# Gathers moved ahead of an older scatter on GpSimd, two more PSUM banks at the end, and one more tile's statistics on ScalarE, in a vision layer with 16 experts

## The chip, the cores and the metric

The kernel runs on one core of a Trainium2 chip. The metric is the device time of one execution, in microseconds (us), as the median of several runs. Beside it stands one profiled execution, from which all rows below come. Engines are called PE (TensorE matmul) and PEld (its weight load), DVE (VectorE), ACT (ScalarE), POOL (GpSimd) and SP (SyncE, which issues DMAs only).

## The reference, cut to what matters

A batch of 32 images is cut into 36 patches each; with a class token that makes 37 x 32 = 1184 tokens of width 192. The layer norm of each patch (768 values), a projection, a second norm, a long convolution by Fourier products, and then 16 experts, of which each takes its own 148 best tokens:

```python
scores = sigmoid(x @ gate_weight.T)
capacity = ceil(n / E * TOP_K)                      # 148
topk_score, topk_ids = top_k(scores.T, capacity)
xg = x[topk_ids]                                    # the gather
gate = silu(einsum('ecd,efd->ecf', xg, Wg))
up = einsum('ecd,efd->ecf', xg, Wu)
out = einsum('ecf,edf->ecd', gate * up, Wd)
out = out * topk_score[..., None]
y = zeros((n, d)).at[topk_ids.reshape(-1)].add(out.reshape(-1, d))   # the scatter
return y + shared
```

## The kernel before

The tokens stand in 11 tiles of 112 rows. The program is written engine by engine, in five blocks, and each engine takes its instructions in the order in which they are written; semaphores (`wait_ge`, `then_inc`) are all that joins them.

**The patch statistics.** Mean and variance of each patch tile are computed by DVE for tiles 0 to 7 (`patch_stats`: two `bn_stats` of 384 columns for each tile, then an aggregate, L700 to L705) and by ACT for tiles 8 to 10 (`ACT_STATS = 8`; one pass for the mean, L560, and one for the sum of squares, L564). POOL makes 1/sqrt from them with a power instruction (`inv_std`, L409, and L442 with L444 for ACT's tiles) and raises `rs1` once for each of three groups of tiles (0 to 3, 4 to 7, 8 to 10). DVE waits for `rs1` in `embedded` (L729), once for each group. Between the first group and the second, DVE does the work of the convolution's coefficients (L782 to L807), which PE waits for at L1006.

**The experts.** PE runs one step for each expert e: the gate and up products (L1211 to L1224), with the transposes of the tokens of expert e+1 in their midst and at their end (L1193), and then the down product of expert e-1 (L1256 for its first 128 rows, L1265 for the other 20). ACT and DVE make the hidden rows between the two (L645, L936) and scale the outputs into `ob` (L659, L941, L944). The weights lie in a ring of two; SP asks for the gate and up weights of expert e+2 as soon as PE is through with those of e (L379), and for the down weights behind the down product (L382).

**POOL's DMAs.** A gather reads the 148 rows of one expert from the table `x3d` into one of two buffers `xg`, in two halves (L497); it waits for the transposes that free the buffer (`xg_T`) and for its index list (`idx_done`). The lists come in five groups; DVE reads the third (experts 6 to 9) at the end of its step 3. A scatter adds the 148 scaled rows of one expert to the output in HBM, in two halves (L506); it waits for `ob_done`, and for the scatter before to land (`scat`), since two experts can add to the same row. After the first gathers, the loop issues gather(e), then scatter(e-3).

**The banks at the end.** PSUM has eight banks. Down products write bank 5 (the 128 rows) and bank 7 (the rest), so each waits until DVE has read the one before (`ob_done`). Bank 4 holds the transposed tokens, bank 6 the index lists, which are finished by step 6. After the loop PE does down(14), the gate and up products of expert 15 in halves, and down(15).

Of the kernel before, what the change touches and what calls it, by code (L numbers as in the profile page):

```python
# [9 lines left out]
BF16 = mybir.dt.bfloat16  # L10
I32 = mybir.dt.int32
U32 = mybir.dt.uint32
ALU = mybir.AluOpType
ACT = mybir.ActivationFunctionType

P = 128
# [4 lines left out]
D = 192  # L21
# [13 lines left out]
E = 16  # L35
# [69 lines left out]

ACT_STATS = 8

# [66 lines left out]
def vit_kernel(nc, xT, xtok, W, lnw, tokc, ssmT, gwT, Wexp, Wsh, cf, ci, cw, out):  # L174
    ctx = ExitStack()
    with ctx:
# [47 lines left out]
        ssq = sb("ssq", [TP, NT])  # L224
        scrap = conv[0:TP, 2 * PD:2 * PD + 3 * PD // 2].bitcast(BF16).rearrange("p (t c) -> p t c", c=PD)
        nmu = sb("nmu", [TP, 3, NT])
# [84 lines left out]
        Jb = bank[6][:, 0:1]  # L311
        rest_ps = bank[7][:, 0:QD]

# [77 lines left out]
        def _(pool):  # L391
# [10 lines left out]
            def inv_std(k, a, b, ready, done, shift=True, whole=False):  # L402
# [7 lines left out]
                if not shift:  # L410
# [27 lines left out]
            g_.tensor_tensor(bp, bp, posr, ALU.add).then_inc(s["bp_done"], 1)  # L438
            inv_std(0, *GROUPS[1], "stats1", "rs1", shift=False)
            inv_std(1, *GROUPS[0], "mv2_done", "rs2")  # L440
            pool.wait_ge(s["ssq_done"], NT - ACT_STATS)
            own(g_.tensor_scalar(ve[:, 0, ACT_STATS:NT], ssq[:, ACT_STATS:NT], 1.0 / PD, EPS, ALU.mult, ALU.add))  # L442
            own.settle()
            g_.tensor_tensor(rs[:, 0, ACT_STATS:NT], ve[:, 0, ACT_STATS:NT], half[:, ACT_STATS:NT],  # L444
                             ALU.pow).then_inc(s["rs1"], 1)
            inv_std(1, *GROUPS[1], "mv2_done", "rs2")
# [53 lines left out]
            def scatter(e):  # L500

                if e:
                    pool.wait_ge(s["scat"], 32 * e)
                for hf, (_, n) in enumerate(PART):
                    pool.wait_ge(s["ob_done"], 2 * e + 1 + hf)
                    g_.indirect_dma_start(out=out_rows, out_offset=row_list(idn[0:n, e, hf:hf + 1]),  # L506
                                          in_=ob[0:n, e % 2, hf, :], in_offset=None,
                                          compute_op=ALU.add).then_inc(s["scat"], 16)
# [4 lines left out]
            gather(1)  # L513
            for e in range(2, E + 3):
                if e < E:
                    pool.wait_ge(s["idx_done"], list_of(e) + 1)
                    pool.wait_ge(s["xg_T"], e - 1)
                    gather(e)
                if e == 3:
                    pool.wait_ge(s["base_st"], 16 * 6)  # L520
                if e >= 3:
                    scatter(e - 3)

        @block.scalar
        def _(act):
# [27 lines left out]
            for h_, (a, b) in enumerate(SLOT_HALVES):  # L553
                act.wait_ge(s["frac_done"], h_ + 1)
                a_(VA[:, a:b, :], VA[:, a:b, :], ACT.Sin, scale=-TWO_PI).then_inc(s["sin_done"], 1)

            act.wait_ge(ld_xk[3], 16)
            act.wait_ge(ld_xk[4], 16)
# [94 lines left out]

            def copy_rest(e, k, last=0):


                act.wait_ge(s["o_done"], e + 1 + last)
                for i in range(4):
                    ins = a_(rest[:, k, i * QD:(i + 1) * QD], rest_ps[i * QG:i * QG + RC, :], ACT.Copy)  # L659
                ins.then_inc(s["rest_done"], 1)  # L660
# [16 lines left out]
            with act.Fori(3, E // 2 - 1) as i:  # L677
                step(i * 2 + 1, 1)
                step(i * 2 + 2, 0)
            copy_rest(E - 2, 0)  # L680
            silu(E - 1, 0)
# [4 lines left out]
        def _(dve):  # L686
# [87 lines left out]
            dve.wait_ge(ld_xk[2], 16)  # L774
            patch_stats(4, 8)
            fractions(1)
# [161 lines left out]

            def outputs(e, k):
                dve.wait_ge(s["o_done"], e + 1)  # L940
                v.tensor_tensor(ob[:, k, 0, :], bank[5][:, 0:D],  # L941
                                scs[:, bass.ds(e, 1), 0].to_broadcast([P, D]), ALU.mult).then_inc(s["ob_done"], 1)
                dve.wait_ge(s["rest_done"], e + 1)
                v.tensor_tensor(ob[0:RC, k, 1, :], rest[:, k, :],  # L944
                                scs[0:RC, bass.ds(e, 1), 1].to_broadcast([RC, D]), ALU.mult).then_inc(s["ob_done"], 1)
# [24 lines left out]
            dve.wait_ge(s["scat"], 32 * (E - 3))  # L970
            outputs(E - 2, 0)
            hidden(E - 1, 1, 0)
# [5 lines left out]
        def _(pe):  # L978
# [271 lines left out]

            def down_rows(k, a, b):

                for f in range(a, b):
                    for g in range(P // MG):
                        c = slice(g * MG, (g + 1) * MG)
                        mm = t_.matmul(bank[5][c, 0:D], hT[:, k, f, c], ring[:, k, WD + f * D:WD + (f + 1) * D],  # L1256
                                       start=(f == 0), stop=(f == FT - 1), skip_group_check=True)
                return mm

            def down_rest(k, a, b):  # L1260

                for f in range(a, b):
                    for g in range(4):
                        o = WD + f * D + g * QD
                        mm = t_.matmul(rest_ps[g * QG:g * QG + RC, :], hT[:, k, f, P:CAP],  # L1265
                                       ring[:, k, o:o + QD], start=(f == 0), stop=(f == FT - 1),
                                       skip_group_check=True)
                return mm
# [40 lines left out]
            pe.wait_ge(s["h_done"], 2 * E - 2)  # L1309
            pe.wait_ge(s["ob_done"], 2 * E - 4)  # L1310
            down(0, E - 2, 16 * (E // 2))
            pe.wait_ge(s["xgT_done"], E)
            pe.wait_ge(ld_gu[1], 16 * (E // 2))
            gate_up_half(1, 0)
# [74 lines left out]
```

## Time and profile before

| | us |
|---|---|
| median of 3 runs | 284.45 (284.28 to 284.68) |
| the profiled execution | 282.69 |
| its span, first to last instruction | 280.6 |
| PE busy | 234.4 (84%) |
| DVE busy | 143.2 (51%) |
| POOL busy | 135.3 (48%) |
| ACT busy | 96.9 (35%) |

The profile lists each instruction with its line in the kernel, its start and its duration, and in brackets the idle time just before it with what ended it. The chain of waits follows the work that ended last backwards, at each step to what released it. The stage of the experts begins at about 130 us and is 150 us long. Busy shares are means over stages of different kinds, and a busy POOL or PE need not be the one that is waited for. Matmuls overlap, so their durations add up to more than the time they take; distances between starts are what counts.

### The profile page before, as it was taken

To read this page: it belongs to the slowest core of one execution; us is meant where nothing else is said; L and a number is where in the kernel's file an instruction comes from. 1 tells how busy PE (TensorE), PEld (TensorE's weight loads), DVE (VectorE), ACT (ScalarE), POOL (GpSimd) and SP (SyncE) were. 2 spreads that over 40 slices of the span, in tenths; PEclk is the share of its full clock that TensorE was granted. 3 is DMA by queue.
4 is the path that set the end of the run, shared out by engine and by line. 5 is a ranking of instruction groups with operands and counts; after the bars stand their busy time and mean duration, and the time that the engine had idled before them with its cause. 6 is when DMAs were issued, how large, how long until landed. Compare 5 with 4: busy or idle time off the path is not lost.

```text
span 280.6 us, 7306 instructions
## 1 busy us (share of the span) xinstructions
PE 234.4 (84%) x3077; PEld 188.5 (67%) x3077; DVE 143.2 (51%) x359; ACT 96.9 (35%) x239; POOL 135.3 (48%) x148
## 2 busy tenths in 40 slices
PE   0499966398679998898899998999899999798950
PEld 0498966143344444887888897898788788787840
DVE  1698999999844888574454334323122121122210
ACT  2889842653365333001232222323133222133110
POOL 4321431558961345227416755366545675533641
PEclk9999995759999999799999999999999999999995
DMA  7999966000111000023467788676877677864411
GB/s 219 297 323 342 319 243 266 8 1 0 50 54 36 0 0 0 2 61 104 157 197 221 206 267 281 194 193 206 277 258 213 203 224 254 282 204 96 97 19 16
DMA packets 17554, 44.83 MB, mean 160 GB/s; under 512 B 3018, under 2 KB 11332, under 8 KB 15476
## 3 DMA queue, kind: packets, MB, share of 16 engines
q1 hardware_dynamic: 12468, 40.08, 41.6%
q0 software_dynamic: 4352, 3.64, 9.2%
q10 hardware_dynamic: 704, 0.67, 0.9%
q8 instruction: 24, 0.39, 0.6%
q14 instruction: 6, 0.05, 0.1%
HBM read 40.67 MB, written 3.71 MB: 158 GB/s over the span
## 4 chain that ended last, share of the span: by engine, by line
PE 38%; DMA 20%; DVE 15%; POOL 11%; issue 8%; ACT 4%; SPq 1%; POOLq 1%; DVEq 0%; ACTq 0%
DMA co<-x3d,idm 10%; PE bank L1256 7%; DMA ring<-in_xtok 6%; PE fw L1222 6%; POOL out L506 5%; PE fw L1211 3%; PE fw L1213 3%; DMA out<-co,idn 3%; PE fw L1101 2%; PE fw L1099 2%; PE bank L1193 2%; DVE RA L899 2%; PE fw L1100 2%; POOL co L497 2%; PE bank L1265 2%
## 5 line engine op out<-in xcount | busy, mean ns | idle before, releaser
L506 POOL DMA_INDIRECT out<-co,idn x32 | 48.5, 1515 | 54.3 <-DVE co L944 39.4
L936 DVE TENSOR_TENSOR conv<-conv,fw 128x444 f32<-128x444 f32 x32 | 19.8, 618 | 67.1 <-ACT conv L645 65.3
L497 POOL DMA_INDIRECT co<-x3d,idm x32 | 34.8, 1087 | 23.1 <-DVE scs L919 10.4
L645 ACT ACTIVATE conv<-fw 128x444 f32<-128x444 f32 x32 | 17.3, 541 | 69.0 <-PE fw L1224 65.0
L1211 PE MATMUL fw<-conv,ring 128*128 128x148 f32 x180 | 38.7, 296 | 1.3 <-DVE conv L936 0.8
L1213 PE MATMUL fw<-conv,ring 128*128 128x148 f32 x180 | 37.3, 289 | 0.0
L1256 PE MATMUL bank<-ring,conv 128*32 128x192 f32 x768 | 34.8, 328 | 1.5 <-issue 1.5
L409 POOL TENSOR_TENSOR rs<-ve,half 112x4 f32<-112x4 f32 (+3 forms) x14 | 15.8, 1132 | 31.4 <-DVE ve L721 17.3
L1211 PEld LDWEIGHTS fw<-conv,ring 128*128 128x128 f32 x180 | 28.2, 190 | 2.4 <-ACT conv L640 1.5
L1256 PEld LDWEIGHTS bank<-ring,conv 128*32 128x32 f32 x768 | 23.8, 110 | 6.9 <-issue 1.8
L1213 PEld LDWEIGHTS fw<-conv,ring 128*128 128x128 f32 x180 | 28.4, 190 | 0.0
L1222 PE MATMUL fw<-conv,ring 64*128 64x148 f32 x180 | 26.6, 295 | 0.0
L1224 PE MATMUL fw<-conv,ring 64*128 64x148 f32 x180 | 26.6, 295 | 0.0
L1222 PEld LDWEIGHTS fw<-conv,ring 64*128 64x128 f32 x180 | 23.3, 187 | 2.5 <-issue 2.5
L659 ACT ACTIVATE rest<-bank 20x48 f32<-20x48 f32 x64 | 13.0, 203 | 34.6 <-PE bank L1265 34.1
L1224 PEld LDWEIGHTS fw<-conv,ring 64*128 64x128 f32 x180 | 23.3, 187 | 0.0
L941 DVE TENSOR_TENSOR co<-bank,scs 128x192 f32<-128x192 f32 x16 | 5.7, 357 | 24.6 <-PE bank L1265 23.2
L475 POOL TENSOR_TENSOR RB<-conv 128x395 f32<-128x395 f32 (+1 forms) x9 | 9.2, 1025 | 18.6 <-ACT conv L622 18.6
L994 PE MATMUL fw<-big,RA 128*112 128x192 f32 x96 | 16.1, 328 | 0.6 <-DMA RA<-in_xT 0.5
L994 PEld LDWEIGHTS fw<-big,RA 128*112 128x112 f32 x96 | 15.5, 177 | 1.3 <-DMA RA<-in_xT 1.3
L1022 PE MATMUL fw<-u,dft 112*112 112x384 f32 (+1 forms) x24 | 11.7, 624 | 5.3 <-issue 4.6
L571 ACT ACTIVATE u<-h,nm,rs 112x192 f32<-112x192 f32 x22 | 10.6, 537 | 14.1 <-POOL nm L415 14.1
(193 smaller groups left out, 428.9 us busy)
## 6 DMA issues: line engine op xcount, KB each, us to landing
ring<-in_Wexp SPq DMA_DIRECT2D x16, 1152.0 KB, 6.4
ring<-in_Wexp SPq DMA_DIRECT2D x16, 576.0 KB, 5.1
RA<-in_xT SPq DMA_DIRECT2D x2, 1344.0 KB, 16.0
ring<-in_xtok SPq DMA_DIRECT2D x2, 672.0 KB, 8.8
ring<-in_xtok SPq DMA_DIRECT2D x1, 1344.0 KB, 18.1
RA<-in_xT SPq DMA_DIRECT2D x1, 1008.0 KB, 19.9
wsh<-in_Wsh SPq DMA_DIRECT2D x1, 864.0 KB, 16.0
x3d<-u SPq DMA_DIRECT2D x5, 168.0 KB, 2.1
```

Of the source, the lines that this page charges most:

```text
L409: ins = g_.tensor_tensor(rs[:, k, a:b], ve[:, k, a:b], half[:, a:b], ALU.pow)
L497: g_.indirect_dma_start(out=xg[0:n, e % 2, hf, :], out_offset=None, in_=x3d, in_offset=row_list(idm[0:n, e, hf:hf + 1])).then_inc(gath[e % ...
L506: g_.indirect_dma_start(out=out_rows, out_offset=row_list(idn[0:n, e, hf:hf + 1]), in_=ob[0:n, e % 2, hf, :], in_offset=None, compute_op=A ...
L645: a_(sg[:, hf, :], bank[2 * hf][:, 0:3 * CAP], ACT.Silu).then_inc(s["silu_done"], 1)
L659: ins = a_(rest[:, k, i * QD:(i + 1) * QD], rest_ps[i * QG:i * QG + RC, :], ACT.Copy)
L936: v.tensor_tensor(hT[:, k, 3 * hf:3 * hf + 3, :].rearrange("p f c -> p (f c)"), sg[:, hf, :], bank[2 * hf + 1][:, 0:3 * CAP], ALU.mult).th ...
L994: mm = t_.matmul(Zb(t), xT_sb[:, c, t * TP:(t + 1) * TP], Wc[:, c, :], start=(c == 0), stop=(c == KC - 1))
L1211: t_.matmul(G[:, c], w[:, WG + a:WG + a + P], xgT[:, k, 0, :], start=(f % 3 == 0), stop=False, skip_group_check=True)
L1213: t_.matmul(U[:, c], w[:, WU + a:WU + a + P], xgT[:, k, 1, :], start=(f % 3 == 0), stop=False, skip_group_check=True)
L1222: t_.matmul(G[:, c], w[D2:P, a:a + P], xgT[D2:P, k, 1, :], start=False, stop=(f % 3 == 2), skip_group_check=True)
L1224: mm = t_.matmul(U[:, c], w[0:D2, a:a + P], xgT[0:D2, k, 0, :], start=False, stop=(f % 3 == 2), skip_group_check=True)
L1256: mm = t_.matmul(bank[5][c, 0:D], hT[:, k, f, c], ring[:, k, WD + f * D:WD + (f + 1) * D], start=(f == 0), stop=(f == FT - 1), skip_group_ ...
```

## The change

Three things are changed.

On POOL the loop runs one round longer and issues scatter(e-4) behind gather(e), not scatter(e-3).

At the end, down(14) writes bank 6 and bank 4 in place of 5 and 7. It no longer waits for `ob_done`; the wait for `xgT_done`, which says that the last transposed tokens have been copied out of bank 4, stands ahead of it now.

`ACT_STATS` is 7: tile 7 goes from DVE to ACT. POOL's power for tiles 4 to 7 is dropped, and one over columns 4 to 10 takes the place of it and of that for ACT's tiles; it comes after ACT's sums and raises `rs1` by 2. The power of the second norm's first group is moved ahead of it.

```diff
-ACT_STATS = 8
+ACT_STATS = 7
...
-            inv_std(0, *GROUPS[1], "stats1", "rs1", shift=False)
             inv_std(1, *GROUPS[0], "mv2_done", "rs2")
             pool.wait_ge(s["ssq_done"], NT - ACT_STATS)
             own(g_.tensor_scalar(ve[:, 0, ACT_STATS:NT], ssq[:, ACT_STATS:NT], 1.0 / PD, EPS, ALU.mult, ALU.add))
             own.settle()
-            g_.tensor_tensor(rs[:, 0, ACT_STATS:NT], ve[:, 0, ACT_STATS:NT], half[:, ACT_STATS:NT],
-                             ALU.pow).then_inc(s["rs1"], 1)
+            pool.wait_ge(s["stats1"], ACT_STATS)
+            g_.tensor_tensor(rs[:, 0, 4:NT], ve[:, 0, 4:NT], half[:, 4:NT], ALU.pow).then_inc(s["rs1"], 2)
...
-            for e in range(2, E + 3):
+            for e in range(2, E + 4):
...
-                if e == 3:
+                if e == 4:
                     pool.wait_ge(s["base_st"], 16 * 6)
-                if e >= 3:
-                    scatter(e - 3)
+                if e >= 4:
+                    scatter(e - 4)
...
+            act.wait_ge(ld_xk[2], 16)
             act.wait_ge(ld_xk[3], 16)
...
-            patch_stats(4, 8)
+            patch_stats(4, ACT_STATS)
...
             pe.wait_ge(s["h_done"], 2 * E - 2)
-            pe.wait_ge(s["ob_done"], 2 * E - 4)
-            down(0, E - 2, 16 * (E // 2))
             pe.wait_ge(s["xgT_done"], E)
+            pe.wait_ge(ld_wd[0], 16 * (E // 2))
+            down_rows(0, 0, FT, o=6)
+            down_rest(0, 0, FT, r=4).then_inc(s["o_done"], 1)
```

The readers of expert 14's down product, `copy_rest` on ACT and `outputs` on DVE, are given banks 4 and 6.

POOL's queue at the start of the expert stage, from gather(3) on, in the kernel before (`co<-x3d` is half a gather, `out<-co` half a scatter; scatter(0) is the one that waits for `base_st`):

```order
L497 DMA co<-x3d,idm 128x192 [waits xg_T,idx_done]
L497 DMA co<-x3d,idm 20x192
L506 DMA out<-co,idn 1184x192 [waits ob_done,base_st]
L506 DMA out<-co,idn 1184x192 [waits ob_done]
L497 DMA co<-x3d,idm 128x192 [waits xg_T,idx_done]
L497 DMA co<-x3d,idm 20x192
L506 DMA out<-co,idn 1184x192 [waits ob_done,scat]
```

And in the changed kernel, from gather(3) on as well:

```order
L495 DMA co<-x3d,idm 128x192 [waits xg_T,idx_done]
L495 DMA co<-x3d,idm 20x192
L495 DMA co<-x3d,idm 128x192 [waits xg_T,idx_done]
L495 DMA co<-x3d,idm 20x192
L504 DMA out<-co,idn 1184x192 [waits ob_done,base_st]
L504 DMA out<-co,idn 1184x192 [waits ob_done]
L495 DMA co<-x3d,idm 128x192 [waits xg_T,idx_done]
L495 DMA co<-x3d,idm 20x192
L504 DMA out<-co,idn 1184x192 [waits ob_done,scat]
```

Gather(4) has moved ahead of scatter(0), and so on for each pair behind it.

POOL's queue around the patch statistics in the kernel before (`rs` is the power's result, `ssq` ACT's sums of squares):

```order
L438 TENSOR_TENSOR tok<-tok 112x192 [waits ld_t]
L409 TENSOR_TENSOR rs<-ve,half 112x4 [waits stats1]
L409 TENSOR_TENSOR rs<-ve,half 112x4 [waits mv2_done]
L415 TENSOR_TENSOR nm<-nmu,rs 112x4 [waits p_own]
L442 TENSOR_SCALAR ve<-ssq 112x3 [waits ssq_done]
L444 TENSOR_TENSOR rs<-ve,half 112x3 [waits p_own]
```

And in the changed kernel:

```order
L437 TENSOR_TENSOR tok<-tok 112x192 [waits ld_t]
L408 TENSOR_TENSOR rs<-ve,half 112x4 [waits mv2_done]
L414 TENSOR_TENSOR nm<-nmu,rs 112x4 [waits p_own]
L440 TENSOR_SCALAR ve<-ssq 112x4 [waits ssq_done]
L443 TENSOR_TENSOR rs<-ve,half 112x7 [waits stats1,p_own]
```

The power that waited for `stats1` alone is gone, and its four columns stand in the last row, behind ACT's sums.

## Rows read from the trace of the kernel before

**Rows 1.** The page's chain of waits, shares of the span by line.

```profile
DMA co<-x3d,idm 10%; PE bank L1256 7%; DMA ring<-in_xtok 6%; PE fw L1222 6%; POOL out L506 5%; PE fw L1211 3%; PE fw L1213 3%; DMA out<-co,idn 3%; PE fw L1101 2%; PE fw L1099 2%; PE bank L1193 2%; DVE RA L899 2%; PE fw L1100 2%; POOL co L497 2%; PE bank L1265 2%
```

**Rows 2.** Waits from 130 us on: engine, line, releaser: total us, times, longest.

```profile
PEld bank L1193 <- DMA co<-x3d,idm: 6.2, 7, 1.7
```

**Rows 3.** PE's timeline: start, us, engine, line, operation, shapes, count [idle <-releaser].

```profile
145.67 0.52 PE L1211 MATMUL fw<-conv,ring 128*128 128x148 f32 x2
...
153.64 0.52 PE L1211 MATMUL fw<-conv,ring 128*128 128x148 f32 x2
...
189.93 0.52 PE L1211 MATMUL fw<-conv,ring 128*128 128x148 f32 x2
...
245.46 0.44 PE L1193 MATMUL bank<-cst,co 128*128 128x128 f32 x2 [1.47 <-DMA co<-x3d,idm]
...
250.36 0.52 PE L1211 MATMUL fw<-conv,ring 128*128 128x148 f32 x2
```

**Rows 4.** POOL's timeline, first scatter and second half of the gather behind it.

```profile
147.05 1.65 POOL L506 DMA_INDIRECT out<-co,idn  x1 [5.65 <-DVE co L944]
...
152.05 0.92 POOL L497 DMA_INDIRECT co<-x3d,idm  x1 [0.31 <-issue]
```

**Rows 5.** The chain of waits in order of time, one gather: start, us, what.

```profile
238.69 6.72 DMA co<-x3d,idm
```

**Rows 6.** Line L379, gate and up weights asked for by SP.

```profile
DMA to landing us min/median/max: 5.5/6.0/7.5
```

**Rows 7.** DVE's timeline, statistics and the work behind them.

```profile
22.25 3.78 DVE L700 BATCH_NORM_STATS2 st<-ring 112x6 f32<-112x384 f32 x8 [1.15 <-DMA ring<-in_xtok]
26.07 0.42 DVE L703 BATCH_NORM_AGGREGATE mv<-st 112x2 f32<-112x12 f32 x4
...
26.68 2.35 DVE L770 SCALAR_TENSOR_TENSOR RB<-RB 128x2112 f32<-128x2112 f32 x1
...
44.67 1.37 DVE L729 SCALAR_TENSOR_TENSOR h<-fw,rs,cbias 112x192 f32<-112x192 f32 x4
...
48.80 0.96 DVE L742 TENSOR_TENSOR h<-h,tok 112x768 f32<-112x768 f32 x1
```

**Rows 8.** ACT's timeline, first of three statistics tiles and the work after the third.

```profile
30.93 0.83 ACT L560 ACTIVATE conv<-ring 112x768 bf16<-112x768 f32 x1
...
36.17 1.85 ACT L571 ACTIVATE h<-h,nm,rs 112x192 f32<-112x192 f32 x4
```

**Rows 9.** POOL's timeline, the power instructions and the scaling ahead of one.

```profile
26.85 3.06 POOL L409 TENSOR_TENSOR rs<-ve,half 112x4 f32<-112x4 f32 x1 [8.83 <-DVE ve L705]
...
36.35 0.84 POOL L442 TENSOR_SCALAR ve<-ssq 112x3 f32<-112x3 f32 x1 [2.69 <-ACT conv L564]
37.28 1.84 POOL L444 TENSOR_TENSOR rs<-ve,half 112x3 f32<-112x3 f32 x1
47.98 1.65 POOL L409 TENSOR_TENSOR rs<-ve,half 112x4 f32<-112x4 f32 x1 [8.87 <-DVE ve L721]
```

**Rows 10.** PE's timeline, expert 14's down product.

```profile
259.93 2.16 PE L1256 MATMUL bank<-ring,conv 128*32 128x192 f32 x48 [1.50 <-issue]
```

**Rows 11.** POOL's timeline, first halves of the last three scatters.

```profile
259.80 1.57 POOL L506 DMA_INDIRECT out<-co,idn  x1 [4.61 <-DVE co L941]
...
265.18 1.57 POOL L506 DMA_INDIRECT out<-co,idn  x1 [2.11 <-DMA out<-co,idn]
...
271.68 1.74 POOL L506 DMA_INDIRECT out<-co,idn  x1 [3.23 <-DMA out<-co,idn]
```

**Rows 12.** The chain of waits in order of time, scatter(14) landing.

```profile
267.06 4.09 DMA out<-co,idn
```

**Rows 13.** DVE's timeline, first output rows of experts 13 and 15.

```profile
258.68 0.36 DVE L941 TENSOR_TENSOR co<-bank,scs 128x192 f32<-128x192 f32 x1 [1.83 <-PE bank L1265]
...
270.55 0.36 DVE L941 TENSOR_TENSOR co<-bank,scs 128x192 f32<-128x192 f32 x1 [1.37 <-PE bank L1256]
```

**Rows 14.** One expert step: start:end, length, busy us by engine, PEclk, DMA share, GB/s.

```profile
145.67:153.64 7.97, 7.97 (x156) 7.14 (x149) 3.61 (x6) 2.20 (x7) 5.01 (x4) 1.00 0.78 246
```

More of the change, by code:

```diff
@@ L224, in vit_kernel @@
         ssq = sb("ssq", [TP, NT])
-        scrap = conv[0:TP, 2 * PD:2 * PD + 3 * PD // 2].bitcast(BF16).rearrange("p (t c) -> p t c", c=PD)
+        scrap = conv[0:TP, 2 * PD:2 * PD + 2 * PD].bitcast(BF16).rearrange("p (t c) -> p t c", c=PD)
         nmu = sb("nmu", [TP, 3, NT])
@@ L311, in vit_kernel @@
         Jb = bank[6][:, 0:1]
-        rest_ps = bank[7][:, 0:QD]
         @block.sync
@@ L652, in _, with copy_rest @@
             gathered(1, 1)
-            def copy_rest(e, k, last=0):
+            def copy_rest(e, k, last=0, b=7):
                 act.wait_ge(s["o_done"], e + 1 + last)
                 for i in range(4):
-                    ins = a_(rest[:, k, i * QD:(i + 1) * QD], rest_ps[i * QG:i * QG + RC, :], ACT.Copy)
+                    ins = a_(rest[:, k, i * QD:(i + 1) * QD], bank[b][i * QG:i * QG + RC, 0:QD], ACT.Copy)
                 ins.then_inc(s["rest_done"], 1)
@@ L679, in _ @@
                 step(i * 2 + 2, 0)
-            copy_rest(E - 2, 0)
+            copy_rest(E - 2, 0, b=4)
             silu(E - 1, 0)
@@ L937, in hidden, with outputs @@
                                 bank[2 * hf + 1][:, 0:3 * CAP], ALU.mult).then_inc(s["h_done"], 1)
-            def outputs(e, k):
+            def outputs(e, k, b=5):
                 dve.wait_ge(s["o_done"], e + 1)
-                v.tensor_tensor(ob[:, k, 0, :], bank[5][:, 0:D],
+                v.tensor_tensor(ob[:, k, 0, :], bank[b][:, 0:D],
                                 scs[:, bass.ds(e, 1), 0].to_broadcast([P, D]), ALU.mult).then_inc(s["ob_done"], 1)
@@ L970, in _ @@
             dve.wait_ge(s["scat"], 32 * (E - 3))
-            outputs(E - 2, 0)
+            outputs(E - 2, 0, b=6)
             hidden(E - 1, 1, 0)
@@ L1249, in gate_up_half, with down_rows @@
                 mm.then_inc(s["gu_done"], 1)
-            def down_rows(k, a, b):
+            def down_rows(k, a, b, o=5):
                 for f in range(a, b):
@@ L1255, in down_rows, with down_rest @@
                         c = slice(g * MG, (g + 1) * MG)
-                        mm = t_.matmul(bank[5][c, 0:D], hT[:, k, f, c], ring[:, k, WD + f * D:WD + (f + 1) * D],
+                        mm = t_.matmul(bank[o][c, 0:D], hT[:, k, f, c], ring[:, k, WD + f * D:WD + (f + 1) * D],
                                        start=(f == 0), stop=(f == FT - 1), skip_group_check=True)
                 return mm
-            def down_rest(k, a, b):
+            def down_rest(k, a, b, r=7):
                 for f in range(a, b):
@@ L1264, in down_rest @@
                         o = WD + f * D + g * QD
-                        mm = t_.matmul(rest_ps[g * QG:g * QG + RC, :], hT[:, k, f, P:CAP],
+                        mm = t_.matmul(bank[r][g * QG:g * QG + RC, 0:QD], hT[:, k, f, P:CAP],
                                        ring[:, k, o:o + QD], start=(f == 0), stop=(f == FT - 1),
```

## The prediction

> **What bounds the kernel now.** I read the chain of waits first. Its largest entry is neither an engine nor the weights: 10% of the span is the DMA that gathers an expert's tokens, `co<-x3d` [rows 1]. So I went to the list of who waited for whom. TensorE's weight loads stood still for that gather 7 times, 6.2 us in all, the longest 1.7 us [rows 2]. The reader is to see that TensorE is the bound of the expert stage, except where a gather is late.
>
> TensorE's own timeline gives the size a second time. An undisturbed expert step (24 matmuls, two transposes, 24 matmuls, two transposes, then the down product of the expert before) is the distance from 145.67 to 153.64, 7.97 us. The seven steps from 189.93 to 250.36 should take 7 x 7.97 = 55.79 us and take 60.43, 4.64 us more [rows 3]. Of the 6.2 us of waits that leaves about 1.5 for steps 3 and 5, where the remaining two waits lie. The last wait before 250.36 is 1.47 us long and ends at 245.46 [rows 3].
>
> Why are the gathers late? GpSimd takes its DMAs in program order. Scatter(0) goes out at 147.05, as soon as VectorE has made its rows, and only behind it come the halves of gather(4), the second at 152.05 [rows 4]. The data of the worst gather then need 6.72 us, 238.69 to 245.41 [rows 5], and TensorE wants them in the middle of the next step. Call T(s) the end of the gate and up products of step s; T(2) is 151.0 (153.64 less the 2.6 us of a down product). The late gather's second half leaves at about T(s)+1, lands at up to T(s)+7.7, and is wanted at T(s) + 2.6 for the down product + 3.1 for the next 24 matmuls, T(s)+5.7.
>
> **Part 1, the order on GpSimd.** Nothing is added or removed: 32 gathers and 32 scatters stay, but gather(e+1) now stands ahead of scatter(e-3) instead of behind it. What it still waits for is the transposes that free its buffer, and they end at T(e-2). So at T(s) GpSimd now issues the gather of expert s+3, and before the gather of s+2: each is sent one step earlier. Its second half leaves at about T(s)+2, lands by T(s)+8.7 at the worst latency, and is wanted at T(s)+5.7+7.97 = T(s)+13.7. About 5 us are to spare, so all seven waits go: **-6.2 us**. The lower bound is the 4.64 us of the regular steps, should steps 3 and 5 keep theirs.
>
> What the move passes on GpSimd's queue: the scatter of step s, which has its rows at about T(s)+4, after the down product and VectorE's scaling. The gather's two issues are over by then, so the scatter leaves as before. Even a scatter some us late is hidden: VectorE waits for it only when it wants that output buffer back, two experts later. One place is different: gather(6) waits for an index list that VectorE reads at the end of step 3, so scatter(2) now stands behind that wait. It leaves some 3 us later, its buffer is wanted more than one step later, and the cost is nothing. The SyncE queue is unchanged.
>
> The weights for the step after next leave at T(s) too and land in 5.5 to 7.5 us [rows 6]; they are wanted at T(s) + 2.6 + 7.97 = T(s)+10.6, so they do not become the next late thing. The gathers met them at the same point of the step before.
>
> **Part 2, one tile's statistics.** VectorE loses two of the eight instructions that take 3.78 us from 22.25 (0.95) and one of the four aggregates that take 0.42 (0.1): 1.0 us [rows 7]. It is on the chain: the next instruction, 2.35 us at 26.68, follows at once and gates ScalarE's second sine, and VectorE then runs nearly without a pause until 44.67, where it takes the second group of tiles [rows 7]. That point comes at 43.65 if the new wait there is met.
>
> The new wait: the scale factors of tiles 4 to 7 now come with those of tiles 8 to 10, after ScalarE's share. ScalarE takes three tiles from 30.93 to 36.17, 1.75 us each [rows 8]. Started 1.0 earlier with four, it ends at 36.93. GpSimd's scaling of the sums took 0.84 us for three columns, 36.35 to 37.19, and the power 1.84 for three [rows 9]; now the first ends by about 38.05. The power over seven columns is not in the trace. From the nearest rows, 1.65 us for four columns at 47.98 makes 2.9, and the worst, 3.06 for four at 26.85, makes 5.4 [rows 9]. I take 3.5, near the 4.3 that 1.84 for three gives but with less of a fixed part in it: done at 41.5, at the worst at 43.4. Both are ahead of 43.65. Behind the longer wait on GpSimd stands only work that starts at 47.98, and the first group's factors were moved in front of it. ScalarE's normalising of the first group slips from 36.17 to 36.9 and is read by VectorE only beside the instruction of 48.80 [rows 7]. The first experts' weights are asked for 0.7 us later and are used some 90 us later. From 44.67 on I see only work that waits for this chain, and no fixed arrival, so the gain is carried to the experts: **-1.0 us**, between -1.1 and +1.1 (below).
>
> A rule speaks against this part. At 26.85 GpSimd's power began just after VectorE's instruction of 26.68 and took 3.06 us, ending 0.9 after that instruction's end: GpSimd was held up [rows 7, 9]. The Trainium skill (SBUF — State Buffer, Who interferes with whom) says that a VectorE instruction with two SBUF inputs and a GpSimd instruction that reads SBUF exclude each other, for the whole instruction of whichever began first. By that, a power that starts first would stop VectorE on the chain. The trace does not bear this half out: the power at 47.98 ran to 49.63 across VectorE's instruction of 48.80, which still took 0.96 us [rows 7, 9].
>
> **Part 3, two more banks.** Expert 14's down product no longer waits for expert 13's output to leave banks 5 and 7; that wait is 1.50 us, up to 259.93 [rows 10]. The wait that is moved ahead, for the copy of the last gathered tokens, is met before. But the end is set by the scatters, each of which waits for the one before to land: GpSimd starts scatter(13) at 259.80, (14) at 265.18 and (15) at 271.68 [rows 11]. Scatter(14) lands at 267.06 + 4.09 = 271.15 [rows 12]. Expert 15's rows are scaled by VectorE at 270.55 + 0.36 = 270.91, and GpSimd follows such an end by 0.76 us (258.68 + 0.36 to 259.80), at 271.67 [rows 11, 13]. So TensorE holds the last scatter by at most 0.5 us, and I take **-0.3**; bounds 0 and -0.5. The rest of the 1.5 us disappears in the wait for the landing.
>
> **The sum.** 6.2 + 1.0 + 0.3 = 7.5 us. The profiled execution took 282.69 us (a span of 280.6 and 2.09 around it), so it would take 275.2. The median of the runs shown is 284.45, 1.76 above it, and I carry the difference over: 284.45 - 7.5 = **276.9 us**.
>
> **The rivals.**
> A, the front gives nothing or costs. If the seven-column power holds VectorE up for its own length (4 columns cost 0.9 after the hold at 26.85, so seven some 1.6), or ends after 43.65, the 1.0 us becomes between 0 and a loss of 1.1 (1.6 waited less some 0.5 of overlap). The time is 284.45 - 6.5 = 278.0 to 279.1. For it: the hold at 26.85. Against it: the 0.96 us at 48.80. Chance 0.15. The rule of the Trainium skill that is named above (SBUF — State Buffer) would give this result if the power comes first.
> B, part of the gathers stay late. Should gather(6) still wait for its list, and the others be slowed as they now leave together with weights of a denser stage, half of the 6.2 us stays: 280.0. Against it: 5 us to spare. Chance 0.07.
> C, more is gained than the profile shows. If the 1.76 us by which the other runs are longer lie in the same gather waits, they go as well: 275.1. Nothing in one trace speaks for or against. Chance 0.15.
> D, slower: the weights become the bound. DMA engines are busy 0.78 of an undisturbed step [rows 14], and steps without waits leave less time for the same bytes. If the gate and up weights land later than T(s)+10.6, each of some 12 steps waits. To turn 7.5 us into a loss it takes more than 0.63 us per step, so landings over 11.2 us, against 7.5 for the slowest now [rows 6]; at 12 us the loss is 12 x 1.4 - 7.5 = 9.3, and the time 293.7. Against it: the undisturbed steps already run at that rate, with TensorE busy for all 7.97 us at the full granted clock [rows 14]. Chance 0.03.
>
> **How the numbers follow.** The forecast has 0.60, with its own range from 276.1 to 277.8. A 0.15, B 0.07, C 0.15, D 0.03. The range reaches down to C and up through A: 274.8 to 279.4, which leaves out D, B and the edges, under 0.2. About 0.2% (0.6 us) is what a measurement of this kernel can tell from no change. A, B and C are all faster by more; I leave 0.02 for mixtures that end within it and 0.03 for D.
>
> **What would show it.** In the profile after: no wait of TensorE for `co<-x3d` past the first step, experts 7 to 14 each 7.97 us apart, gather(4) ahead of the first scatter; six statistics instructions on VectorE's second group, and its second group of tiles at about 43.6; the power over seven columns ending before that; TensorE without a gap before expert 14's down product, and GpSimd still waiting for a landing before each of the last two scatters. I would be wrong if a step's length stays above 7.97 with another name in the wait, or if VectorE's instruction at 43.6 waits for GpSimd.

## The result, and the profile after

The changed kernel takes 276.41 us (median of 4 runs, 273.47 to 279.86), the kernel before 284.37 beside it (282.66 to 284.68): a ratio of 0.9698, 95% interval 0.9609 to 0.9786. The prediction was 276.9 us. The size came out, but not by the predicted steps alone: two steps failed, and what the first one left out sets the end in some executions and not in others. Ratios leave out runs that are over 1.5% above the fastest of their kernel; since here some of those are the kernel's own doing, I also count the runs above 278 us.

The profiled execution of the changed kernel is the longest of the four: 279.86 us, a span of 277.8. First the gathers: TensorE's timeline at the starts of steps and at expert 14's down product, then GpSimd's (start, us, engine, line, operation, shapes, count, and in brackets the idle time before it and its releaser). Lines stand one or two lower than in the kernel before.

```profile
145.66 0.52 PE L1210 MATMUL fw<-conv,ring 128*128 128x148 f32 x2
...
153.63 0.52 PE L1210 MATMUL fw<-conv,ring 128*128 128x148 f32 x2
...
188.29 0.52 PE L1210 MATMUL fw<-conv,ring 128*128 128x148 f32 x2
...
244.29 0.52 PE L1210 MATMUL fw<-conv,ring 128*128 128x148 f32 x2
...
252.15 2.14 PE L1255 MATMUL bank<-ring,conv 128*32 128x192 f32 x48
```

```profile
143.90 0.98 POOL L495 DMA_INDIRECT co<-x3d,idm  x1 [2.51 <-PE bank L1192]
...
147.04 1.65 POOL L504 DMA_INDIRECT out<-co,idn  x1 [0.37 <-DVE co L943]
...
164.74 1.04 POOL L495 DMA_INDIRECT co<-x3d,idm  x1 [6.44 <-DVE scs L918]
...
167.31 1.64 POOL L504 DMA_INDIRECT out<-co,idn  x1 [0.30 <-issue]
```

Seven steps from 188.29 to 244.29 take 56.00 us, where [rows 3] had 60.43, and no wait of TensorE for `co<-x3d` is left past the first transposes, where [rows 2] had seven. Gather(6) still waits 6.44 us for its index list, but TensorE does not wait for it: rival B did not come. Gather(4) leaves ahead of scatter(0) [rows 4], and TensorE comes to expert 14's down product at 252.15 without a gap, where [rows 10] had 1.50 us.

Yet the chain of waits, which is followed back from the work that ended last, has a new largest entry. The page's shares by engine and by line, then the list of who waited for whom (engine, line, releaser: total us, times, longest):

```profile
DMA 29%; PE 29%; issue 12%; POOL 12%; DVE 11%; ACT 2%; SPq 1%; POOLq 1%; DVEq 0%
DMA out<-co,idn 23%; POOL out L504 7%; DMA ring<-in_xtok 6%; PE fw L1021 3%; PE fw L1210 2%; PE fw L1100 2%; PE fw L1221 2%; PE fw L1098 2%; PE fw L1212 2%; PE fw L1099 2%; PE bank L1110 2%; PE bank L1255 2%; POOL co L495 1%; DVE RA L898 1%
```

```profile
POOL out L504 <- DMA out<-co,idn: 33.9, 13, 5.3
...
DVE co L940 <- DMA out<-co,idn: 6.6, 2, 4.2
```

In [rows 1] the gather was first with 10% and the scatter's landing had 3%. Now the landing has 23%. From scatter(2), which leaves at 167.31 behind gather(6)'s wait for its index list, each scatter starts late and holds up the next. Scatter(2) itself left at 164.11 in the kernel before; its second half, issued at 169.25, also takes 2.72 us to issue where others take 1.4. In the chain in order of time, landings (start, us; each of a scatter's second half) read like this:

```profile
178.58 5.89 DMA out<-co,idn
...
226.31 6.97 DMA out<-co,idn
...
251.75 6.26 DMA out<-co,idn
...
260.17 3.58 DMA out<-co,idn
```

In the kernel before, second halves landed in 2.7 to 4.1 us, with a median of 3.0 (both halves together: 3.7, at most 4.3). At the end TensorE, VectorE and GpSimd of the changed kernel stand like this:

```profile
261.42 1.18 PE L1255 MATMUL bank<-ring,conv 128*32 128x192 f32 x24
```

```profile
258.04 0.36 DVE L940 TENSOR_TENSOR co<-bank,scs 128x192 f32<-128x192 f32 x1 [4.16 <-DMA out<-co,idn]
...
263.77 0.36 DVE L940 TENSOR_TENSOR co<-bank,scs 128x192 f32<-128x192 f32 x1 [2.40 <-DMA out<-co,idn]
```

```profile
258.28 1.58 POOL L504 DMA_INDIRECT out<-co,idn  x1 [5.14 <-DMA out<-co,idn]
...
268.99 1.58 POOL L504 DMA_INDIRECT out<-co,idn  x1 [1.72 <-DMA out<-co,idn]
```

TensorE is through at 262.6, 7.8 us before its 270.4 in the kernel before, but scatter(15) leaves at 268.99, only 2.7 earlier than in [rows 11].

The front, on VectorE and GpSimd:

```profile
22.20 2.86 DVE L699 BATCH_NORM_STATS2 st<-ring 112x6 f32<-112x384 f32 x6 [1.18 <-DMA ring<-in_xtok]
...
25.62 2.35 DVE L769 SCALAR_TENSOR_TENSOR RB<-RB 128x2112 f32<-128x2112 f32 x1
...
43.28 1.36 DVE L728 SCALAR_TENSOR_TENSOR h<-fw,rs,cbias 112x192 f32<-112x192 f32 x4
...
47.40 0.96 DVE L741 TENSOR_TENSOR h<-h,tok 112x768 f32<-112x768 f32 x1
```

```profile
37.04 0.20 POOL L440 TENSOR_SCALAR ve<-ssq 112x4 f32<-112x4 f32 x1 [4.25 <-ACT conv L563]
37.38 1.68 POOL L443 TENSOR_TENSOR rs<-ve,half 112x7 f32<-112x7 f32 x1
46.58 1.65 POOL L408 TENSOR_TENSOR rs<-ve,half 112x4 f32<-112x4 f32 x1 [7.52 <-DVE ve L720]
```

VectorE takes its second group of tiles at 43.28, 1.39 us ahead of [rows 7]; the power over seven columns takes 1.68 us and ends at 39.06. But the two kernels' first transposes of gathered tokens start at 130.16 and 130.17 us: in this execution nothing of the 1.39 us is left by then.

### The profile page after: what moved, and what is told of

Read it like the earlier page. It is cut to its first block, busy times and chain, and to the rows that moved or that the text cites. A ratio compares the mean times of both kernels' runs of the same rounds, so it can differ in the third digit from the quotient of the medians.

```text
span 277.8 us, 7306 instructions
## 1 busy us (share of the span) xinstructions
PE 234.8 (85%) x3077; PEld 190.9 (69%) x3077; DVE 141.6 (51%) x356; ACT 98.6 (35%) x243; POOL 133.7 (48%) x147
## 4 chain that ended last, share of the span: by engine, by line
DMA 29%; PE 29%; issue 12%; POOL 12%; DVE 11%; ACT 2%; SPq 1%; POOLq 1%; DVEq 0%
DMA out<-co,idn 23%; POOL out L504 7%; DMA ring<-in_xtok 6%; PE fw L1021 3%; PE fw L1210 2%; PE fw L1100 2%; PE fw L1221 2%; PE fw L1098 2%; PE fw L1212 2%; PE fw L1099 2%; PE bank L1110 2%; PE bank L1255 2%; POOL co L495 1%; DVE RA L898 1%; DVE RB L795 1%
## 5 line engine op out<-in xcount | busy, mean ns | idle before, releaser
L504 POOL DMA_INDIRECT out<-co,idn x32 | 49.6, 1549 | 39.8 <-DMA out<-co,idn 33.9
L495 POOL DMA_INDIRECT co<-x3d,idm x32 | 35.7, 1116 | 33.4 <-DVE scs L918 17.5
L1255 PE MATMUL bank<-ring,conv 128*32 128x192 f32 x768 | 34.7, 328 | 0.0
L408 POOL TENSOR_TENSOR rs<-ve,half 112x4 f32<-112x4 f32 (+3 forms) x13 | 13.0, 1002 | 32.1 <-DVE ve L720 26.8
L1255 PEld LDWEIGHTS bank<-ring,conv 128*32 128x32 f32 x768 | 23.6, 110 | 5.5 <-issue 0.2
L1021 PE MATMUL fw<-u,dft 112*112 112x384 f32 (+1 forms) x24 | 12.4, 658 | 5.3 <-issue 4.5
L983 PE MATMUL bank<-Wr,vec 128*128 128x192 f32 (+1 forms) x24 | 6.4, 448 | 11.2 <-DMA Wr<-in_W 11.2
```

What stands on the lines that cost most here:

```text
L408: ins = g_.tensor_tensor(rs[:, k, a:b], ve[:, k, a:b], half[:, a:b], ALU.pow)
L495: g_.indirect_dma_start(out=xg[0:n, e % 2, hf, :], out_offset=None, in_=x3d, in_offset=row_list(idm[0:n, e, hf:hf + 1])).then_inc(gath[e % ...
L1021: mm = t_.matmul(fw[q % 2][0:TP, i, 0:(b - a) * D], dft[:, o:o + TP], x, start=True, stop=True)
L1255: mm = t_.matmul(bank[o][c, 0:D], hT[:, k, f, c], ring[:, k, WD + f * D:WD + (f + 1) * D], start=(f == 0), stop=(f == FT - 1), skip_group_ ...
```

## The experiments

Two things were open. Do the late scatters set the end (theory), or are their waits hidden, as the prediction had it (rival)? And is the gain of the front carried to the experts, or lost before? Each group of runs has the kernel before beside it on the same chip.

**Lists early.** The index lists of three groups are read one step sooner on ScalarE, VectorE and TensorE, so that gather(6), and scatter(2) behind it, need not wait.

```diff
-            step(2, 0)
-            step(3, 1, group=2)
-            step(4, 0)
-            step(5, 1, group=3)
-            step(6, 0, group=4)
+            step(2, 0, group=2)
+            step(3, 1)
+            step(4, 0, group=3)
+            step(5, 1, group=4)
+            step(6, 0)
```

The changed kernel again, on the same chip:

> The changed kernel once more, for a second profile and more times. Theory 1 (the scatters): in the changed kernel scatter(2) leaves some 3 us later, behind gather(6), which waits for its index list; from then on each scatter waits for the one before to land, because a late scatter meets the weights asked for at the end of each gate and up product and needs 5 to 7 us instead of 3 to 4. This chain, not TensorE, sets the end. Then the times spread by 2 us and more, as the landings do, around 276.4, and in the profile GpSimd's idle time before most scatters ends with a landing. Theory 2 (TensorE): TensorE's last product sets the end, as in the kernel before, and the waits for landings cost nothing; the times differ by the granted clock in the stretches before 125 us. Then TensorE's last product ends within 2 us of the last scatter's start, and the spread follows the clock.

With lists early:

> The changed kernel with the third, fourth and fifth index lists made and read one step earlier (steps 2, 4 and 5 in place of 3, 5 and 6), so that gather(6) finds its list ready and scatter(2) leaves as soon as its rows are made. Theory 1: the chain of scatters keeps up with TensorE, GpSimd waits for a landing only before the last two scatters, and the end follows TensorE: a span of about 272.5, 274.5 us, with a spread under 1 us. Theory 2: as the changed kernel, 276.4, with the same spread.

Measured: 273.95 us for the changed kernel (8 runs, 271.71 to 283.52, 3 above 278) and 274.05 with lists early (6 runs, 273.33 to 275.39), 285.38 for the kernel before; ratios 0.9624 (0.9560 to 0.9688) and 0.9663 (0.9607 to 0.9719). The waits of the kernel with lists early:

```profile
POOL out L504 <- DVE co L943: 14.1, 12, 2.5
POOL out L504 <- DVE co L940: 10.5, 4, 4.7
...
POOL out L504 <- DMA out<-co,idn: 1.7, 1, 1.7
```

Scatters leave as soon as VectorE has made their rows; the wait at gather(6)'s list is what starts the chain. The medians are equal, though, as theory 2 had it, and only the spread is smaller, 2.1 us and not under 1. The runs above 278 us are gone, but the changed kernel's second profile (278.74 us) shows that such a run need not have a late end. GpSimd waits 27.0 us for landings there, in 12 pieces, as theory 1 had it, and still scatter(15) leaves 1.3 us behind TensorE's end, as theory 2 had it.

**Two chains.** Odd experts' scatters go to a table of their own, so the output lacks them, and each scatter waits only for the one two before.

```diff
-                    pool.wait_ge(s["scat"], 32 * e)
+                    pool.wait_ge(scatp[e % 2], 32 * (e // 2))
...
-                    g_.indirect_dma_start(out=out_rows, ...
+                    g_.indirect_dma_start(out=(y3d if e % 2 else out_rows), ...
```

> The changed kernel in which the scatters of odd experts add to a table of their own in HBM, so that the output lacks them, and each scatter waits only for the landing of the one two before. The bytes, the instructions and their order on GpSimd stay. Theory 1: no scatter is held by a landing, and the end is TensorE's last product plus one scatter: TensorE's last product ends at 262.6 in the profile of the changed kernel, the last scatter would start at 263.9 and the span end 8.9 later, at 272.8, so 274.9 us. Theory 2: the same time as the changed kernel, 276.4.

273.72 us (271.40 to 277.49, none above 278), ratio 0.9624 (0.9555 to 0.9692), without a wait of GpSimd for a landing. By the median this is the changed kernel's time again, and below the 274.9 of theory 1. By the trace the lateness is gone: from scatter(5) on GpSimd waits for VectorE's rows, and scatter(15) leaves 1.3 us behind TensorE's end (264.03 and 262.77; theory 1 had 263.9 and 262.6).

**Light weights.** Why a late scatter stays late:

```diff
-                    sp.dma_start(ring[:, k, 0:WD], Wexp[bass.ds(e + 2, 1), :, 0:WD].rearrange(
+                    sp.dma_start(ring[:, k, 0:WD // 8], Wexp[bass.ds(e + 2, 1), :, 0:WD // 8].rearrange(
```

> The changed kernel, with the gate and up weights that SyncE asks for in the loop (experts 3 to 14) cut to an eighth of their columns; the products there use what is left in the ring from earlier experts, so the hidden rows of these experts are not the reference's. Theory W (the scatters that leave late land slowly because they share the DMA engines with these weights): the landing that GpSimd waits for falls from 5.3 to 7.0 us to about 3 to 4, the chain of scatters catches up within three or four experts, scatter(15) leaves at about 264, not 269, and the profiled span is about 273. Theory Q (they land slowly because they leave right behind a gather in the same queue): the landings stay at 5 to 7 us, the scatters stay 7.5 to 9 us apart with GpSimd waiting for landings some 12 times and 25 to 34 us in all, and the span stays at 276 to 278.

Here the hidden rows of experts 3 to 14 are not the reference's. 273.52 us (272.00 to 277.60), a span of 270.2. GpSimd's scatters (3), (4) and (5):

```profile
172.31 1.65 POOL L504 DMA_INDIRECT out<-co,idn  x1 [0.42 <-DMA out<-co,idn]
...
178.54 1.64 POOL L504 DMA_INDIRECT out<-co,idn  x1 [0.30 <-issue]
...
186.75 1.64 POOL L504 DMA_INDIRECT out<-co,idn  x1 [1.54 <-DVE co L943]
```

Scatter(2) was as late as ever, and by scatter(5) the queue waits for VectorE's rows again; 4.1 us of landing waits are left, two of the three at the end of the kernel. The scatters still stand right behind gathers here, and (3), (4) and (5) land 2.8 us after the start of their second halves, so it is the weights beside them that make them land slowly: theory W. The cut also makes the gathers' surroundings lighter, but TensorE's own time from the second group of transposes to its end is the same as with lists early (126.39 and 126.41 us).

**The parts apart.** The new order of gathers and scatters alone, the patch statistics alone, lists early without the statistics, order with banks, and order with early lists:

> The kernel before with the new order of gathers and scatters alone (scatter(e-4) behind gather(e)). Both theories: no wait of TensorE for a gather, 6.2 us gone from TensorE's path. Theory 1: the late chain of scatters gives part of it back at the end: 278 to 281 us with a spread over 2 us, and TensorE idle at the end for several us before the last scatter. Theory 2: 284.4 - 6.2 = 278.2, with a spread under 1 us.

> The kernel before with the fourth statistics tile on ScalarE and its seven-column power alone; order of gathers and banks as before. Theory F (the gain of the front is lost again before the experts, in the stretch from 60 to 120 us where the granted clock is low at times): VectorE takes its second group of tiles about 1.4 us earlier (43.3, not 44.67), but the transposes that end the front start within 0.3 us of 130.17, and the time is within 0.4 us of the kernel before. Theory G (the gain is carried and only the profiled execution hid it): they start about 1.0 to 1.4 us earlier, near 129, and the time is 1.0 to 1.4 us below the kernel before (ratio 0.995 to 0.9965).

> The changed kernel with the three index lists that are read inside the expert steps each read one step earlier, once more, beside the next kernel. Both theories: GpSimd waits for a landing at most twice in the loop, 1 to 3 us in all; time about 0.966 of the kernel before, with no run far above the others (a spread of some 2 to 3 us).

> The same kernel with the lists early, but the patch statistics as in the kernel before (three tiles on ScalarE, two powers). No chain of scatters can hide a difference here. Theory F: within 0.4 us of the kernel with the fourth tile on ScalarE. Theory G: 1.0 to 1.4 us slower than it (a ratio to the kernel before of about 0.971, against 0.966).

> The kernel before with the new order of gathers and scatters and the two banks; patch statistics as before, index lists where they were. In all runs so far the new order alone gave a ratio of 0.973, and order, banks and early lists together 0.964. Theory B (TensorE holds the end in most runs, so the bank wait of 1.5 us counts in full): the ratio is about 0.967 to 0.968, 1.5 us below the order alone. Theory L (the late scatters hold the end, so that banks are worth 0.3 us at most, as predicted): 0.972, and the difference comes with the early lists. In the profile both expect some 12 waits of GpSimd for a landing, and no wait of TensorE ahead of expert 14's down product.

> The kernel before with the new order of gathers and scatters, and the index lists of the third, fourth and fifth group each one step earlier; banks and statistics as before. Theory B: a ratio of about 0.971 to 0.973, since TensorE still waits 1.5 us ahead of expert 14's down product. Theory L: about 0.966, since no scatter is late. In the profile both expect at most two waits of GpSimd for a landing inside the loop.

Measured (the kernel before beside them: 285.38 for the first row and for the two above, 283.82 for the next three, 283.55 for the last two):

| kernel | median | runs | ratio |
|---|---|---|---|
| order alone | 276.27 | 274.94 to 280.67, 1 of 6 above 278 | 0.9732 (0.9670 to 0.9793) |
| statistics alone | 282.57 | 280.61 to 287.60 | 0.9948 (0.9913 to 0.9983) |
| all, lists early | 274.71 | 273.39 to 276.31, 0 of 6 | 0.9661 (0.9607 to 0.9715) |
| lists early, no statistics | 274.42 | 273.86 to 279.29, 1 of 7 | 0.9639 (0.9592 to 0.9686) |
| order and banks | 280.30 | 275.22 to 281.42, 5 of 6 | 0.9885 of the medians, no interval |
| order and lists early | 277.24 | 274.10 to 279.35, 3 of 6 | 0.9743 (0.9672 to 0.9815) |

The order alone lies below what either theory of its text had (278 us or more). Three runs with order and lists early lie above 278 us although no scatter in the loop is late in that kernel's profile, so a count of such runs does not single out the late chain; what makes these three long was not found.

Times vary by some us from the front. The traces take that out: I measure from the start of TensorE's second group of four transposes (136.28 in the kernel before) to the end of its last group of L1255 and to the start of scatter(15).

| kernel | second transposes | to TensorE's end | to scatter(15) |
|---|---|---|---|
| before | 136.28 | 134.13 | 135.40 |
| order alone | 135.97 | 128.15 | 129.42 |
| order and lists early | 135.87 | 128.08 | 129.35 |
| order, banks, lists early | 136.82 | 126.40 | 128.17 |
| all, lists early (first run) | 136.02 | 126.41 | 128.22 |
| order and banks | 137.24 | 126.50 | 132.77 |
| changed, first | 136.27 | 126.33 | 132.72 |
| changed, second | 139.93 | 126.45 | 127.77 |
| changed, third (below) | 133.57 | 126.56 | 132.86 |
| two chains | 136.46 | 126.31 | 127.56 |
| light weights | 133.57 | 126.39 | 127.65 |

So the order is worth 6.0 us, and the banks 1.2 where the scatters are on time (129.35 to 128.2): theory B was right about that. Its ratio for order and early lists, 0.971 to 0.973, lies within the measured interval (0.9672 to 0.9815), and theory L's 0.966 does not. The late chain costs some 4.5 us or nothing: order with banks and the changed kernel's first and third profiles end late, its second does not, and no profile does in which the lists are early, the landings are not waited for in turn, or the weights are light. The time of order and banks was foreseen by neither; its one profile has the late chain, and why 5 of its 6 runs lay above 278 us, and one of 6 with the order alone, is open.

What decides it stands at scatter(12). In the second run of the changed kernel GpSimd's queue and SyncE's (the second of the two transfers on L387 brings expert 15's down weights, and goes out at the row's end) were:

```profile
254.47 1.38 POOL L504 DMA_INDIRECT out<-co,idn  x1 [0.30 <-issue]
257.69 1.58 POOL L504 DMA_INDIRECT out<-co,idn  x1 [1.83 <-DVE co L943]
```

```profile
248.18 8.30 SPq L387 DMA_DIRECT2D ring<-in_Wexp  x2
```

And in the first:

```profile
251.75 1.39 POOL L504 DMA_INDIRECT out<-co,idn  x1 [0.30 <-issue]
258.28 1.58 POOL L504 DMA_INDIRECT out<-co,idn  x1 [5.14 <-DMA out<-co,idn]
```

```profile
244.42 8.45 SPq L387 DMA_DIRECT2D ring<-in_Wexp  x2
```

There the second half of scatter(12) is issued by 255.85, 0.6 us before the weights at 256.48, and the next scatter waits for its rows only. Here it is issued by 253.14, 0.3 behind the weights at 252.87, and lands 6.26 us after its start. The order alone has the first pattern (252.00 against 252.54); order with banks (254.40 against 254.08) and the changed kernel's third profile (250.46 against 250.23) have the second. No run moved that transfer alone, so this is the meeting that goes with the loss, not a cause shown by itself.

**The changed kernel a third time, and stores held back.** SyncE stores the rows that every expert adds to while the first gathers are on their way. With early lists I held them back:

```diff
             flat = out.rearrange("b l d -> (b l) d")
+            sp.wait_ge(gath[0], 32)
             for a, b in ((0, 5), (5, NT - 1)):
```

> The changed kernel with the lists early, and with SyncE's stores of the rows that every expert adds to (the base of the output) held back until the first expert's gather has landed. Theory S (these stores make the first gather land late in some executions: 5.1 to 5.6 us after the end of its issue in three profiled executions of seven with the new statistics, where TensorE then waits 1.8 to 2.2 us for it): the first gather lands in 3.0 to 3.6 us, TensorE does not wait at the first transposes, and the median is 0.5 to 1 us below the kernel with early lists (274.0 to 274.7 on two chips), about 273.5. Rival (the gather is late by itself, or the stores then meet the second gather and the weights of expert 2): no gain, or up to 2 us lost, 274.5 to 276.5.

> The changed kernel once more, beside the three others of this call. Theory L: its profile has again 10 or more waits of GpSimd for a landing, 25 us or more in all; if the front is not late (first transposes before 131 us) the last scatter leaves 3 to 5 us after TensorE has made its rows, and the span is 274 or more. Theory B: the median is that of the kernel with early lists, 274, since in most executions the landings are quick enough.

The changed kernel took 277.14 us (8 runs, 274.13 to 282.80, 3 above 278), ratio 0.9697 (0.9632 to 0.9762), and its profile has the late chain: 34.1 us of waits for a landing in 13 pieces, and scatter(15) at 266.43, 6.3 us behind TensorE's 260.13:

```profile
266.43 1.58 POOL L504 DMA_INDIRECT out<-co,idn  x1 [1.84 <-DMA out<-co,idn]
```

Theory L had 10 or more waits, 25 us or more, and a span of 274 or more (275.2 here); they came out, though 6.3 us is more than its 3 to 5. Theory B's median of 274 did not, on this chip. Early lists with late stores took 273.61 (272.64 to 274.90), ratio 0.9675 (0.9630 to 0.9719): no run lies within the upper half of the changed kernel's. By the medians the two are 3.5 us apart, by the ratios they are not clear of each other. What of it the stores give is not settled: TensorE does not wait at the first transposes, but neither did it in one of the two profiles with early lists alone.

## Why the prediction was right, and where it failed

**Gathers, -6.2 us: right.** 5.98 us in the traces with the order alone, by the predicted mechanism. By the medians the order alone is worth 7.6 us (0.9732 of 284.4; 5.9 to 9.4), so rival C's surplus of 1.76 us lies within the interval; no trace shows such a surplus.

**"Even a scatter some us late is hidden", and scatter(2) behind gather(6)'s list costs "nothing": this is the step that failed.** I priced the lateness against the output buffer alone, and once. But each scatter waits for the landing of the one before, and a late one meets gate and up weights that an on-time one misses: scatters (3) to (12) take 5.3 to 7.0 us to land, not 2.7 to 4.1. So the lateness is kept from expert to expert. Light weights dissolve it, two chains do too, early lists prevent it, and at the end it costs some 4.5 us in the profiles in which scatter(12) goes out behind the last down weights. In 20 runs of the changed kernel 7 lay above 278 us, in 18 with early lists and all parts (late stores among them) none did; of the 7, two were profiled, one with a late end and one without. The same lateness also came to the output buffer at last: VectorE waits 4.16 us for it at 258.04.

**Banks, -0.3: right in sign, mis-sized.** It is 1.2 us where no chain is late (129.35 to 128.2). I had taken scatter(14)'s landing of 4.09 us as fixed [rows 12]; in three of the four profiles with banks and lists early scatter(15) waits for VectorE's rows, and not for a landing. In the late profiles scatter(15) waits for a landing and leaves 6.3 us behind TensorE's end, so what the banks give TensorE is hidden there; no late end without the banks was profiled.

**Front, -1.0: the local gain is right and larger, the claim that it is carried failed.** Six statistics instructions, 2.86 us, and the power in time, as predicted; the power took 1.68 us, not my 3.5. I had scaled rows of three and four columns that were long for another reason, a wait behind VectorE (below). Without it the power takes 0.55, 0.71, 0.85 and 1.01 us for one to four columns (81.69, 79.91, 61.91 and 50.29 us in the changed kernel's trace); 0.15 per column from there makes about 1.5 for seven, by estimate. The step that failed is "I see only work that waits for this chain, and no fixed arrival, so the gain is carried". TensorE's index products (L1150; L1151 and at 120.01 us in the kernel before) start at 118.46 us on average over nine profiles with the new statistics and at 120.17 over five without. They order themselves by the clock that TensorE was granted from 110 to 120 us: 117.3 at 1.00 (two profiles), 118.0 to 118.3 at 0.83 (four), 118.9 to 120.2 at 0.66 (three), and all five without the change have 0.83. Windows of the kernel before, the changed kernel and its third run (start:end, length, busy us by engine, PEclk, DMA share, GB/s):

```profile
110.00:120.00 10.00, 7.98 (x54) 7.16 (x54) 6.15 (x14) 0.37 (x2) 4.13 (x6) 0.83 0.01 2
```

```profile
110.00:120.00 10.00, 8.34 (x49) 7.52 (x49) 5.42 (x14) 0.00 (x0) 3.41 (x6) 0.66 0.01 2
```

```profile
110.00:120.00 10.00, 7.97 (x80) 6.83 (x79) 6.30 (x18) 0.29 (x1) 3.09 (x5) 1.00 0.01 2
```

So about 2 us are won at 0.83, the one clock at which both kinds were seen, and the executions at 0.66 lie within 1.3 us of the average without the change. That is what goes together; why one kernel was granted 0.66, 0.83 or 1.00 there was not found. Then comes an arrival after all, the first gather. With the statistics alone it stands in the chain of waits (first fence), and the second profile of the changed kernel shows what it can cost (TensorE's transposes, then a window):

```profile
124.70 5.13 DMA co<-x3d,idm
```

```profile
131.09 0.99 PE L1192 MATMUL bank<-cst,co 128*128 128x128 f32 x4 [2.22 <-DMA co<-x3d,idm]
139.93 0.67 PE L1192 MATMUL bank<-cst,co 128*128 128x128 f32 x4
```

```profile
131.09:139.93 8.84, 8.33 (x53) 7.58 (x53) 0.00 (x0) 0.96 (x2) 1.87 (x2) 0.63 0.06 16
```

After 2.22 us of waiting TensorE was granted 0.63 of its full clock over the next step, a mixture of its levels of 1.2 and 2.4 GHz, and the step took 8.84 us, where 130.17 to 136.28 is 6.11. By the second transposes the nine profiles with the change average 135.77 (133.57 to 139.93), the five without 136.44: 0.7 us are left, with more spread. The ratios say 1.5 us for the statistics alone (0.9948, 0.5 to 2.5) and nothing beside early lists (0.9661 against 0.9639): the first is near theory G, whose transposes at 129 us did not come (129.97), the second is theory F. What the front is worth stays open, by these, between 0 and some 1.5 us.

**The rule on the shared port.** Two powers on four columns in the changed kernel, then VectorE's instructions beside the power over seven columns (37.38 to 39.06) and beside the first of the two:

```profile
46.58 1.65 POOL L408 TENSOR_TENSOR rs<-ve,half 112x4 f32<-112x4 f32 x1 [7.52 <-DVE ve L720]
...
50.29 1.01 POOL L408 TENSOR_TENSOR rs<-ve,half 112x4 f32<-112x4 f32 x1 [1.78 <-DVE ve L720]
```

```profile
37.76 1.56 DVE L802 TENSOR_TENSOR RB<-RB,co 128x1344 f32<-128x1344 f32 x1
...
46.41 0.95 DVE L738 TENSOR_TENSOR h<-h,tok 112x768 f32<-112x768 f32 x1
47.40 0.96 DVE L741 TENSOR_TENSOR h<-h,tok 112x768 f32<-112x768 f32 x1
```

The power of 46.58 began behind VectorE's instruction of 46.41 and took 0.64 us longer than the one of 50.29; in the kernel before, those of 26.85 (3.06 us) and 47.98 (1.65) ended 0.88 and 0.87 us after the VectorE instruction that they began behind (26.68 and 47.81). So VectorE held up GpSimd. By the Trainium skill (SBUF — State Buffer, Who interferes with whom) an instruction of VectorE with two SBUF inputs and one of GpSimd that reads SBUF contend; the trace agrees on this side. The other side is not seen: VectorE's instruction of 47.40 ran beside the rest of the power and took 0.96 us, about as long as the one before it. The one of 37.76, also with two inputs, ran beside the seven-column power that had begun first and took 1.56 us, as in the kernel before, where no power ran beside it (39.16). So rival A's price did not arise.

**Rival D** did not come: the weights of the loop land in 5.4 to 7.1 us, and the steps stay at 7.97 to 8.0. The weights do matter, by what they do to a scatter beside them.

**The sum.** 6.0 + 1.2 + 0.7 = 7.9 us, less 4.5 in the late case, against the predicted 7.5. The medians of the changed kernel lie 8.0, 11.4 and 6.4 us below the kernel before in its three comparisons (8.6, 10.7 and 8.6 by the ratios). That 276.41 came within 0.5 us of 276.9 is in part luck: the unpriced late chain costs, banks and order give more, and the mix of the two cases lay near the forecast.

## What to carry to other kernels

When work in a queue is put behind something new, follow not one late item but the chain: if each waits for the landing of the one before, a single delay lasts until issue and landing together are shorter than the distance between items. Take a landing time from transfers that meet the traffic the moved ones will meet. And a gain far ahead of the end is carried only past clocks and arrivals; look at several executions before it is counted.

## What was not expected of the hardware

GpSimd's power took 1.68 us for seven columns and 1.65 for four, but 1.01 for the same four where it did not begin behind a VectorE instruction with two SBUF inputs; behind one, it ended 0.7 us (three columns) or 0.9 us (four) after that instruction. Landings of an accumulating scatter were 2.7 to 4.3 us in the kernel before and 5.3 to 7.0 for late second halves beside weights. A difference of 0.2 to 0.6 us in who goes first, a scatter or a transfer of weights, goes with 4.5 us at the end. The first gather's second half landed in about 3 us or in 5.1 to 5.6 from the start of its issue, with the same distance to the stores before it (gather 3.96 us behind them at 124.70 and 120.74, and 3.96 at 124.41 and 120.45); what decides between the two was not found. In the three late ones, of the 16 signals of that landing 15 are on time and one comes 1.9 to 2.3 us after them.
